# Value blocks in halves and projection turns in two parts, in an attention layer on one core

## The chip, the cores and the metric

One core of a Trainium2 chip runs the whole kernel. The metric is the device time of one execution in microseconds (us), and the time of a kernel is the median over its runs. Engines: PE is TensorE, DVE is VectorE, ACT is ScalarE, POOL is GpSimd, SP is SyncE, which issues the DMAs.

## The reference

One layer over x of shape (4, 1024, 128) in float32, 16 heads of 8 columns.

```python
q, k, v = (x @ W.T + b for the three projections), split into 16 heads of 8
scores = einsum('bqhd,bkhd->bhqk', q, k) / sqrt(8) + bias[h, k]      # a linear bias per head and key
out = einsum('bhqk,bkhd->bqhd', softmax(scores), v).reshape(4, 1024, 128)
x = layernorm(x + out @ Wo.T + bo)
x = layernorm(x + quantised(x) @ quantised(Wf).T + bf)               # 4-bit float in blocks of 32
```

## The kernel before

**Rows, half-slots and units.** A batch row b has 1024 tokens. Its 16 heads lie in 4 slots of 4, and each slot is worked off in two halves of 512 queries: h = 0 to 7 counts these half-slots. A half-slot has 16 units, k = 0 to 15. In each unit PE makes four products that write one PSUM bank each:

- two for the maxima, `max_half` (L572, bf16, 128 queries against 512 keys each). They belong to a unit 24 units ahead (LEAD), and together they fill one of two slots of two banks. DVE reduces such a slot, 128 x 1024, to one column of maxima (`take_pair`, L987) and raises max_taken; `max_half` of a unit waits until the reduction two units before is done.
- two for the scores, `exp_half` (L609, 128 keys against 512 queries). They go into a ring of three banks (4, 5 and 6), and ACT takes the exponential of each into SBUF (L940).

The order on PE within a unit is: first maxima product, first score product, second maxima product, second score product. Each score product first waits (`wait_bank`) until the work that had its bank three turns ago has been read. PE works through its instructions in this order.

**Values.** `weigh_values` (L625) multiplies the exponentials of one tile of 128 keys (kt = 0 to 7) with the values, in float32, for the four heads of the slot, each in 32 columns of the array, into bank 7. It stands behind the odd units only: kt = 0 to 5 at k = 5, 7, 9, 11, 13, 15, and kt = 6 and 7 at k = 1 and 3 of the next half-slot. Each is 4 heads of 512 queries; the profile shows two matmuls for each of the four. ACT copies bank 7 out at k = 3 (`copy_heads`, L875).

**Projection turns.** Seven kinds of work for the next batch row and for the tail of the row before take a bank of the scores' ring in passing, as a turn named "own", at k = 6 and k = 12 (OWN_AT), in the half-slots that `own_work` lists:

```python
return (False, not last, not first or n == 0, not last, not last, not first and n == 0, not first, False)[h]
```

h = 1 projects the queries (L641), h = 2 the attention's output (L661; in row 0 the turned weights), h = 3 the keys (L641), h = 4 the values (L650), h = 5 turns the quantised tiles (L672), and h = 6 is the linear layer (L681). Directly behind the two exponentials of the same unit ACT copies the bank (L837, L861, L842, L848, L853, L867). The order of turns in the ring (TURNS) is: the two scores of unit k, the own turn, the two scores of unit k + 1, and so on, so the first score product of unit k + 2 takes the bank of the own turn.

**DVE and POOL** do the layer norms and the quantisation of the row before between the reductions, at fixed units (h = 3, 4 and 7). In the last row the reductions end 24 units before the scores do, and from there on the ring has six banks.

Of the kernel before, what the change touches and what calls it, by code (L numbers as in the profile page):

```python
# [13 lines left out]
B, L, D = 4, 1024, 128  # L14
HEADS, HD = 16, 8
SLOTS = 4
HPS = HEADS // SLOTS
# [16 lines left out]
VW = 32  # L34
# [143 lines left out]
def layer(nc, x, xt, w_rows, w_t, row_consts, bv, bo, Wf, bf_, dw, da, bias_rows, one_rows, ident_f, ident_b,  # L178
# [8 lines left out]
    with ctx:  # L187
# [108 lines left out]
        def ring(b, h, kind, n):  # L296

            return psum[:, turn_bank(TURN_AT[b, h, kind, n]), :]
# [264 lines left out]
        def _(pe):  # L563
# [46 lines left out]
                                 q_stack[rows, slot, head // 2, qh * HALF:(qh + 1) * HALF], start=True, stop=True)\  # L610
                    .then_inc(scores_ready, 1)

            def weigh_values(b, h, kt):

                H = b * HALVES + h
                slot = h // 2

                pe.wait_ge(probs_ready, b * ROW_EXPS + h * EXPS + 2 * (4 * (kt // 2) + 3) + kt % 2 + 1)
                if kt == 0:
                    if h % 2 == 0:  # L620
                        pe.wait_ge(v_staged, b * SLOTS + slot + 1)
# [22 lines left out]
            def project_values(nb, dst, n):  # L644

                if nb > 0:
                    pe.wait_ge(x_loaded, 16 * nb)
                for t in range(KT // 2):
# [3 lines left out]
                mm.then_inc(v_ready, 1)  # L652

            def project_out(r, dst, tiles):
# [5 lines left out]
                for n, t in enumerate(range(*tiles)):  # L660
                    mm = nc.tensor.matmul(dst[:, n * 128:(n + 1) * 128],  # L661
                                          numer[:, t * 128:(t + 1) * 128], wT[:, 3, :], start=True, stop=True)
                mm.then_inc(o_ready, 1)

            def turn_quantised(r, dst, tiles):
# [5 lines left out]
                for n, t in enumerate(range(*tiles)):  # L671
                    mm = nc.tensor.transpose(flat_dst[:, n * 128:(n + 1) * 128], xq[:, t, :], idb[:, :])  # L672
                mm.then_inc(xqT_ready, 1)

            def linear(r, dst, tiles):
# [3 lines left out]
                for n, t in enumerate(range(*tiles)):  # L679
                    for part in range(3):  # L680
                        mm = nc.tensor.matmul(dst[:, n * 128:(n + 1) * 128],  # L681
                                              xqT[:, t * 128:(t + 1) * 128], wf_parts[:, part, :],
                                              start=(part == 0), stop=(part == 2))
                mm.then_inc(f_ready, 1)


            def keep_warm(bank):
# [67 lines left out]
                    project_values(0, psum[:, 1 - n, :], n)  # L755
            pe.wait_ge(v_copied, 2)

            def batch_row(b, first, last):
                nb, tb = b + 1, b - 1
                for h in range(HALVES):  # L760
                    for k in range(PAIRS):
                        mh, mk = ahead(h, k)
                        more = mh < HALVES or not last
                        if more:
                            mb, mh = (b, mh) if mh < HALVES else (nb, mh - HALVES)
                            if mk == 0 and mh % 2 == 0:
                                loads = mb + 1 if mh > 0 else mb
                                pe.wait_ge(stack_loaded[mh // 2], loads * 16 * 4)
                                if first and h == 0:
                                    pe.wait_ge(consts_rest, 16 * 6)  # L770
                        if k == 0:
                            pe.wait_ge(shift_loaded[h % 2], 32 * (b * SLOTS + h // 2 + 1))
                        for n in range(2):
                            if more:
                                max_half(mb, mh, mk, n)
                            wait_bank((b, h, "exp", 2 * k + n))
                            exp_half(b, h, k, n)
                        left = (0, 1) if last and h == HALVES - 1 else (1, 3)
                        if k in left:
                            if h > 0:  # L780
                                weigh_values(b, h - 1, KT - 2 + left.index(k))
                            elif not first:
                                weigh_values(tb, HALVES - 1, KT - 2 + left.index(k))
                        if k >= 5 and k % 2 == 1:
                            weigh_values(b, h, (k - 5) // 2)
                        if k in OWN_AT:
                            n = OWN_AT.index(k)
                            if own_work(b, h, n):
                                dst, half = ring(b, h, "own", n), (n * KT // 2, (n + 1) * KT // 2)
                                wait_bank((b, h, "own", n))  # L790
                                if h == 1:
                                    project(nb, dst, n, 0, q_ready)
                                if h == 2 and first:
                                    turn_weights(dst)
                                if h == 2 and not first:
                                    project_out(tb, dst, half)
                                if h == 3:
                                    project(nb, dst, n, 1, k_ready)
                                if h == 4:
                                    project_values(nb, dst, n)  # L800
                                if h == 5:
                                    turn_quantised(tb, dst, (0, KT))
                                if h == 6:
                                    linear(tb, dst, half)

            batch_row(0, True, False)
            for b in range(1, B - 1):
# [2 lines left out]
            pe.wait_ge(max_taken, TOTAL_HALVES * PAIRS)  # L810
            project_out(FIRST, psum[:, 0, :], LAST_TILES[FIRST])
            for kt in (KT - 2, KT - 1):
                weigh_values(B - 1, HALVES - 1, kt)
# [13 lines left out]
        def _(act):  # L827
# [103 lines left out]
            def batch_row(b, first, last):  # L931
                nb, tb = b + 1, b - 1
                for h in range(HALVES):
                    H = b * HALVES + h
                    for k in range(PAIRS):
# [8 lines left out]
                            copy_heads(b, h - 1)  # L944
                        if k == 3 and h == 0 and not first:
                            copy_heads(tb, HALVES - 1)
                        if k in OWN_AT:
                            n = OWN_AT.index(k)
# [694 lines left out]
```

## Time and profile before

| | |
|---|---|
| median of 3 runs | 738.69 us (738.32 to 740.1) |
| the profiled execution | 739.49 us, of which the span of the profile is 737.7 |
| PE busy | 665.9 us (90%) |
| DVE busy | 660.5 us (90%) |
| ACT busy | 596.0 us (81%) |
| POOL busy | 222.7 us (30%) |
| mean granted TensorE clock | 0.964 |

Times are from the span's start. A busy PE is modelled: the products of two row groups run side by side, and each record includes the time to fill the array, so it is not PE at its peak. An idle engine costs nothing unless it bounds the kernel. In rows of the order of time, the bracket at the end is the idle time before the instruction and what ended it.

### The profile page before, as it was taken

Reading aid. Unit: us, or ns where it says so; the run is one execution under the profiler, and the core shown is the slowest. Engines: PE = TensorE matmul, PEld = TensorE weight load, DVE = VectorE, ACT = ScalarE, POOL = GpSimd, SP = SyncE. Lnnn points to the kernel's source line nnn. Section 1 sums busy time; section 2 is a strip of 40 time slices with the busy share of each in tenths; the row PEclk is TensorE's granted clock in tenths of the full one; section 3 lists DMA queues with packets and bytes.
Section 4 is the critical chain, followed back from the end, with each engine's and each line's share of the span. In section 5 each row is a group of like instructions: output and inputs, shape, how many; then the busy total and the mean of one; then the engine's idle time right before and its main releaser. Section 6 shows DMA issues by size and latency. Waiting matters only on the chain.

```text
span 737.7 us, 12339 instructions
## 1 busy us (share of the span) xinstructions
PE 665.9 (90%) x4445; PEld 157.8 (21%) x4445; DVE 660.5 (90%) x829; ACT 596.0 (81%) x1137; POOL 222.7 (30%) x370
## 2 busy tenths in 40 slices
PE   8888899999999999999899999999899998899931
PEld 2311122221111121222211221222211121122220
DVE  4689799999999999999999999999999999996387
ACT  5767688888888888898888888898888888889910
POOL 4941610311012415450142414450142113330513
PEclk9969999999999999999999999999999999999965
DMA  3163003333041103342061103342051100000401
GB/s 89 46 168 78 13 16 101 101 75 86 16 116 51 30 16 102 101 101 59 16 144 52 31 16 102 101 100 60 17 116 52 44 2 17 16 16 17 122 21 29
DMA packets 35720, 45.30 MB, mean 61 GB/s; under 512 B 7774, under 2 KB 17893, under 8 KB 35660
## 3 DMA queue, kind: packets, MB, share of 16 engines
q1 hardware_dynamic: 35084, 44.38, 22.6%
q8 instruction: 35, 0.57, 0.3%
q10 hardware_dynamic: 576, 0.14, 0.1%
q14 instruction: 25, 0.20, 0.1%
HBM read 21.77 MB, written 22.74 MB: 60 GB/s over the span
## 4 chain that ended last, share of the span: by engine, by line
PE 46%; DVE 43%; issue 5%; ACT 3%; POOL 3%; POOLq 0%; DVEq 0%; ACTq 0%
DVE neg_max L987 35%; PE psum L572 18%; PE psum L625 17%; PE psum L609 4%; ACT probs L940 2%; PE psum L641 2%; DVE stats L1033 1%; PE psum L661 1%; PE psum L681 1%; PE psum L689 1%; DVE amax L1056 1%; POOL res L1487 1%; PE psum L650 1%; DVE shift_turned L995 1%; DVE moments L1039 0%
## 5 line engine op out<-in xcount | busy, mean ns | idle before, releaser
L987 DVE TENSOR_REDUCE neg_max<-psum 128x1 f32<-128x1024 f32 x488 | 577.4, 1216 | 31.0 <-PE psum L572 26.1
L940 ACT ACTIVATE probs<-psum 128x512 f32<-128x512 f32 x1024 | 533.6, 607 | 84.4 <-PE psum L609 84.0
L609 PE MATMUL psum<-q_stack,k_stack 53*128 53x512 bf16 x1024 | 332.4, 388 | 2.1
L572 PE MATMUL psum<-k_stack,q_stack 51*128 51x512 bf16 x976 | 292.5, 386 | 34.5 <-DVE neg_max L987 21.0
L625 PE MATMUL psum<-probs,v_stage 128*32 128x512 f32 x2048 | 274.9, 609 | 1.0 <-ACT probs L940 0.8
L572 PEld LDWEIGHTS psum<-k_stack,q_stack 51*128 51x128 bf16 x976 | 56.5, 95 | 348.7 <-DVE neg_max L987 279.5
L1342 POOL TENSOR_TENSOR shift_parts<-neg_max,zeros 128x16 bf16<-128x16 f32 x31 | 6.8, 220 | 346.3 <-DVE neg_max L987 346.0
L609 PEld LDWEIGHTS psum<-q_stack,k_stack 53*128 53x128 bf16 x1024 | 71.6, 94 | 84.3 <-ACT probs L940 78.9
L625 PEld LDWEIGHTS psum<-probs,v_stage 128*32 128x32 f32 x2048 | 40.5, 108 | 71.6 <-issue 55.6
L1370 POOL TENSOR_TENSOR v_stage<-v_full,bias_all 128x32 f32<-128x32 f32 x128 | 27.3, 254 | 0.0
L853 ACT ACTIVATE rest<-psum 128x1024 bf16<-128x1024 bf16 (+2 forms) x6 | 4.5, 743 | 25.2 <-PE psum L672 25.2
L1205 DVE CUSTOM_DVE_ANT_0 probs<-psum,probs 128x512 f32<-128x512 f32 x24 | 15.9, 687 | 8.2 <-ACT probs L921 8.1
L875 ACT ACTIVATE heads_sb<-psum 128x512 f32<-128x512 f32 x32 | 19.1, 597 | 3.9 <-PE psum L625 3.1
L1033 DVE BATCH_NORM_STATS2 stats<-res 128x6 f32<-128x128 f32 x64 | 14.6, 280 | 7.4 <-POOL res L1396 7.3
L672 PE MATMUL psum<-idb,rest 128*128 128x128 bf16 x32 | 3.3, 241 | 19.4 <-DVE rest L1146 19.4
L921 ACT ACTIVATE probs<-psum 128x512 f32<-128x512 f32 x24 | 13.5, 596 | 6.4 <-PE psum L713 6.1
L641 PE MATMUL psum<-xT,wT 128*128 128x512 f32 x32 | 18.0, 645 | 0.0
L1408 POOL TENSOR_TENSOR rstd<-var_eps,minus_half 128x8 f32<-128x8 f32 (+2 forms) x12 | 14.8, 1229 | 0.9
L1006 DVE RECIPROCAL denom<-denom 128x256 f32<-128x256 f32 (+1 forms) x3 | 6.8, 2282 | 8.1 <-DMA denom<-head_outputs 8.1
L1390 POOL TENSOR_TENSOR res<-res,x_res 128x1024 f32<-128x1024 f32 x3 | 7.1, 2357 | 18.8 <-ACT res L861 18.8
L1423 POOL TENSOR_TENSOR z<-q_full,inv 128x1024 f32<-128x1024 f32 x3 | 5.7, 1911 | 23.1 <-DVE inv L1087 23.1
L1443 POOL TENSOR_TENSOR z<-z,denom 128x1024 f32<-128x1024 f32 x3 | 7.1, 2354 | 18.7 <-DVE denom L1112 18.7
(123 smaller groups left out, 364.1 us busy)
## 6 DMA issues: line engine op xcount, KB each, us to landing
head_outputs<-heads_sb SPq DMA_DIRECT2D x32, 256.0 KB, 2.0
q_stack<-query_rows SPq DMA_DIRECT2D x30, 192.0 KB, 3.9
k_stack<-key_rows_scratch SPq DMA_DIRECT2D x30, 192.0 KB, 5.5
query_rows<-q_parts SPq DMA_DIRECT2D x18, 256.0 KB
key_rows_scratch<-k_parts SPq DMA_DIRECT2D x18, 256.0 KB
x_res<-in_x SPq DMA_DIRECT2D x4, 512.0 KB, 6.9
xT<-in_xt SPq DMA_DIRECT2D x3, 512.0 KB, 5.1
numer<-head_outputs SPq DMA_DIRECT2D x3, 512.0 KB, 4.8
```

The source lines that it names most:

```text
L572: mm = nc.tensor.matmul(max_slot(k)[:, kh, :], q_stack[rows, slot, head // 2, q0:q0 + 128], k_stack[rows, slot, head // 2, kh * 512:(kh + ...
L609: nc.tensor.matmul(ring(b, h, "exp", 2 * k + n), k_stack[rows, slot, head // 2, kt * 128:(kt + 1) * 128], q_stack[rows, slot, head // 2, q ...
L625: mm = nc.tensor.matmul(head_sum[32 * head:32 * head + VW, :], v_stage[:, slot, kt, head, :], probs[:, HPS * (kt // 2) + head, kt % 2, :], ...
L641: nc.tensor.matmul(dst, wT[:, w, :], xT[:, n * 512:(n + 1) * 512], start=True, stop=True)\
L875: nc.scalar.activation(heads_sb[:, h % 2, :], head_sum, ACT.Identity).then_inc(heads_copied, 1)
L921: nc.scalar.activation(lead_excess(m), lead_slot(m)[:, 1, :], ACT.Relu).then_inc(excess_ready, 1)
L940: nc.scalar.activation(probs[:, k, n, :], ring(b, h, "exp", 2 * k + n), ACT.Exp)\
L987: nc.vector.tensor_reduce(neg_max[:, h % 2, column:column + 1], max_slot(k), op=ALU.max, axis=AX.XY, negate=True).then_inc(max_taken, 1)
L1033: last = nc.vector.bn_stats(stats[:, t, :], res[:, t, :])
L1205: nc.vector.tensor_tensor_reduce(out=probs[:, m % PAIRS, 1, :], in0=lead_slot(m)[:, 0, :], in1=lead_excess(m), scale=-1.0, scalar=FLOAT_MA ...
L1370: last = nc.gpsimd.tensor_tensor(v_stage[:, slot, t, :, 0:HD], v_full[:, t, cols].rearrange("p (h d) -> p h d", d=HD), bias_all[:, 0, cols ...
L1408: nc.gpsimd.tensor_tensor(rstd[:, t], var_eps[:, t], minus_half[:, t], ALU.pow).then_inc(tail_g, 1)
```

## The change

Three things, all in the order of work on PE and ACT. The arithmetic is the same.

- **Values:** a block of one key tile is done in two halves of 256 queries, part 0 and part 1, behind successive units. kt = 1 to 5 now stand at k = 6 to 15, and kt = 6 and 7 at k = 0 to 3 of the next half-slot. kt = 0 stays whole at k = 5, and the last half-slot of all keeps its two whole blocks at k = 0 and 1.
- **Projection turns:** each own turn is done in two parts, part 0 behind unit k and part 1 behind unit k + 1 (k = 6 and 12). Projections of queries and keys split into 256 columns each; those made of tiles split their tiles. The turned weights of row 0 come as a whole with part 1.
- **Copies:** ACT copies the bank of an own turn behind the exponentials of unit k + 1 rather than of unit k.

The bank of a turn, the order of turns and what each `wait_bank` waits for are unchanged. The diff without the parts that repeat (project_values, project_out, turn_quantised and linear get the same `part` argument as project):

```diff
@@
-            def weigh_values(b, h, kt):
+            def weigh_values(b, h, kt, part):
...
+                cols = slice(0, HALF) if part is None else slice(part * HALF // 2, (part + 1) * HALF // 2)
...
-                    mm = nc.tensor.matmul(head_sum[32 * head:32 * head + VW, :],
+                    mm = nc.tensor.matmul(head_sum[32 * head:32 * head + VW, cols],
                                           v_stage[:, slot, kt, head, :],
-                                          probs[:, HPS * (kt // 2) + head, kt % 2, :],
-                                          start=(kt == 0), stop=(kt == KT - 1))
-                mm.then_inc(pv_done, 1)
+                                          probs[:, HPS * (kt // 2) + head, kt % 2, cols],
+                                          start=(kt == 0), stop=(kt == KT - 1 and part != 0))
+                if part != 0:
+                    mm.then_inc(pv_done, 1)
...
-            def project(nb, dst, n, w, ready):
+            def project(nb, dst, n, w, ready, part=None):
...
-                nc.tensor.matmul(dst, wT[:, w, :], xT[:, n * 512:(n + 1) * 512], start=True, stop=True)\
-                    .then_inc(ready, 1)
+                a, z = (0, 512) if part is None else (part * 256, (part + 1) * 256)
+                mm = nc.tensor.matmul(dst[:, a:z], wT[:, w, :], xT[:, n * 512 + a:n * 512 + z], start=True, stop=True)
+                if part != 0:
+                    mm.then_inc(ready, 1)
...
+            def own_part(b, h, n, part, first):
+
+                nb, tb = b + 1, b - 1
+                dst, half = ring(b, h, "own", n), (n * KT // 2, (n + 1) * KT // 2)
+                if part == 0:
+                    wait_bank((b, h, "own", n))
+                if h == 1:
+                    project(nb, dst, n, 0, q_ready, part)
+                if h == 2 and first and part == 1:
+                    turn_weights(dst)
+                if h == 2 and not first:
+                    project_out(tb, dst, half, part)
...
-                        left = (0, 1) if last and h == HALVES - 1 else (1, 3)
-                        if k in left:
-                            if h > 0:
-                                weigh_values(b, h - 1, KT - 2 + left.index(k))
-                            elif not first:
-                                weigh_values(tb, HALVES - 1, KT - 2 + left.index(k))
-                        if k >= 5 and k % 2 == 1:
-                            weigh_values(b, h, (k - 5) // 2)
-                        if k in OWN_AT:
...
+                        if last and h == HALVES - 1 and k < 2:
+                            weigh_values(b, h - 1, KT - 2 + k, None)
+                        elif h > 0 and k < 4 and not (last and h == HALVES - 1):
+                            weigh_values(b, h - 1, KT - 2 + k // 2, k % 2)
+                        elif h == 0 and k < 4 and not first:
+                            weigh_values(tb, HALVES - 1, KT - 2 + k // 2, k % 2)
+                        if k == 5:
+                            weigh_values(b, h, 0, None)
+                        if k > 5:
+                            weigh_values(b, h, (k - 4) // 2, k % 2)
+                        for part in range(2):
+                            if k - part in OWN_AT:
+                                n = OWN_AT.index(k - part)
+                                if own_work(b, h, n):
+                                    own_part(b, h, n, part, first)
...
@@ on ACT
-                        if k in OWN_AT:
-                            n = OWN_AT.index(k)
+                        if k - 1 in OWN_AT:
+                            n = OWN_AT.index(k - 1)
```

## Rows read from the trace of the kernel before

**Rows 1.** Groups of the page: engine, operation, count, busy us, mean ns, idle before
```profile
L987 DVE TENSOR_REDUCE neg_max<-psum 128x1 f32<-128x1024 f32 x488 | 577.4, 1216 | 31.0 <-PE psum L572 26.1
```

**Rows 2.** Window and busy us: PE, PEld, DVE, ACT, POOL; granted clock, DMA share, GB/s
```profile
230.00:405.00 175.00, 165.06 (x1155) 37.90 (x1155) 167.45 (x189) 151.84 (x291) 55.46 (x90) 1.00 0.26 67
```

**Rows 3.** Waits of DVE for PE: whole run, 230 to 405, before 65 us
```profile
DVE neg_max L987 <- PE psum L572: 26.1, 74, 1.6
...
DVE neg_max L987 <- PE psum L572: 6.3, 20, 0.5
...
DVE neg_max L987 <- PE psum L572: 3.3, 3, 1.6
```

**Rows 4.** Order of time, a plain stretch: start us, us, engine, line
```profile
244.46 0.39 PE L572 MATMUL psum<-k_stack,q_stack 51*128 51x512 bf16 x1
...
244.89 2.06 ACT L940 ACTIVATE probs<-psum 128x512 f32<-128x512 f32 x4 [0.33 <-PE psum L609]
...
245.11 0.39 PE L572 MATMUL psum<-k_stack,q_stack 51*128 51x512 bf16 x1
...
245.54 0.39 PE L609 MATMUL psum<-q_stack,k_stack 53*128 53x512 bf16 x1
...
245.86 1.06 PE L625 MATMUL psum<-probs,v_stage 128*32 128x512 f32 x8
...
246.86 0.39 PE L572 MATMUL psum<-k_stack,q_stack 51*128 51x512 bf16 x1
```

**Rows 5.** Order of time around a turn at k = 6 (queries)
```profile
239.47 1.13 PE L641 MATMUL psum<-xT,wT 128*128 128x512 f32 x2
...
240.53 0.39 PE L572 MATMUL psum<-k_stack,q_stack 51*128 51x512 bf16 x1
...
240.63 0.69 ACT L837 ACTIVATE q_full<-psum,row_sb 128x512 f32<-128x512 f32 x1 [0.18 <-PE psum L641]
...
240.75 0.38 PE L572 MATMUL psum<-k_stack,q_stack 51*128 51x512 bf16 x1
...
241.16 1.22 DVE L987 TENSOR_REDUCE neg_max<-psum 128x1 f32<-128x1024 f32 x1 [0.37 <-PE psum L572]
...
242.06 0.39 PE L609 MATMUL psum<-q_stack,k_stack 53*128 53x512 bf16 x1
...
242.70 3.62 DVE L987 TENSOR_REDUCE neg_max<-psum 128x1 f32<-128x1024 f32 x3 [0.31 <-PE psum L572]
```

**Rows 6.** A block of values, its second set (a window that begins between), a values' turn
```profile
302.08 1.07 PE L625 MATMUL psum<-probs,v_stage 128*32 128x512 f32 x8
...
302.53 0.61 PE L625 MATMUL psum<-probs,v_stage 128*32 128x512 f32 x4
...
303.61 1.16 PE L650 MATMUL psum<-wT,xT 128*128 128x128 f32 x8
...
304.81 0.60 ACT L848 ACTIVATE v_full<-psum 128x512 f32<-128x512 f32 x1 [0.21 <-PE psum L650]
```

**Rows 7.** DVE's waits: queries 237:253, outputs 258:273, values 303:316, quantised 322:330, linear 342:357
```profile
DVE neg_max L987 <- PE psum L572: 1.6, 5, 0.4
...
DVE neg_max L987 <- PE psum L572: 1.7, 5, 0.4
...
DVE neg_max L987 <- PE psum L572: 0.5, 2, 0.3
...
DVE neg_max L987 <- PE psum L572: 0.8, 2, 0.5
...
DVE neg_max L987 <- PE psum L572: 0.9, 3, 0.3
```

**Rows 8.** A step of the layer norm on DVE beside a turn of the keys
```profile
282.66 0.37 DVE L1039 BATCH_NORM_AGGREGATE moments<-stats 128x2 f32<-128x6 f32 x4
```

**Rows 9.** After a long wait of PE in the first batch row
```profile
86.75 0.39 PE L572 MATMUL psum<-k_stack,q_stack 51*128 51x512 bf16 x1 [2.26 <-DVE neg_max L987]
...
87.28 1.46 PE L625 MATMUL psum<-probs,v_stage 128*32 128x512 f32 x8
```

More of the change, by code:

```diff
@@ L635, in turn_weights, with project_values @@
                 nc.tensor.transpose(dst[:, 0:128], wf_z, idf[:, :]).then_inc(wf_ready, 1)
-            def project(nb, dst, n, w, ready):
+            def project(nb, dst, n, w, ready, part=None):
                 if nb > 0:
                     pe.wait_ge(x_loaded, 16 * nb)
-                nc.tensor.matmul(dst, wT[:, w, :], xT[:, n * 512:(n + 1) * 512], start=True, stop=True)\
-                    .then_inc(ready, 1)
-            def project_values(nb, dst, n):
+                a, z = (0, 512) if part is None else (part * 256, (part + 1) * 256)
+                mm = nc.tensor.matmul(dst[:, a:z], wT[:, w, :], xT[:, n * 512 + a:n * 512 + z], start=True, stop=True)
+                if part != 0:
+                    mm.then_inc(ready, 1)
+            def project_values(nb, dst, n, part=None):
                 if nb > 0:
                     pe.wait_ge(x_loaded, 16 * nb)
-                for t in range(KT // 2):
+                for t in range(KT // 2) if part is None else range(part * KT // 4, (part + 1) * KT // 4):
                     t0 = (n * KT // 2 + t) * 128
@@ L651, in project_values, with project_out @@
                                           start=True, stop=True)
-                mm.then_inc(v_ready, 1)
-            def project_out(r, dst, tiles):
+                if part != 0:
+                    mm.then_inc(v_ready, 1)
+            def project_out(r, dst, tiles, part=None):
                 if isinstance(r, int) and r >= FIRST:
@@ L659, in project_out, with turn_quantised @@
                     pe.wait_ge(tail_g, g_tail(r, "attended"))
-                for n, t in enumerate(range(*tiles)):
+                a, z = tiles if part is None else (tiles[0] + part * KT // 4, tiles[0] + (part + 1) * KT // 4)
+                for t in range(a, z):
+                    n = t - tiles[0]
                     mm = nc.tensor.matmul(dst[:, n * 128:(n + 1) * 128],
                                           numer[:, t * 128:(t + 1) * 128], wT[:, 3, :], start=True, stop=True)
-                mm.then_inc(o_ready, 1)
-            def turn_quantised(r, dst, tiles):
+                if part != 0:
+                    mm.then_inc(o_ready, 1)
+            def turn_quantised(r, dst, tiles, part=None):
                 if isinstance(r, int) and r >= FIRST:
@@ L670, in turn_quantised, with linear @@
                 flat_dst = dst.bitcast(BF16)
-                for n, t in enumerate(range(*tiles)):
+                a, z = tiles if part is None else (tiles[0] + part * KT // 2, tiles[0] + (part + 1) * KT // 2)
+                for t in range(a, z):
+                    n = t - tiles[0]
                     mm = nc.tensor.transpose(flat_dst[:, n * 128:(n + 1) * 128], xq[:, t, :], idb[:, :])
-                mm.then_inc(xqT_ready, 1)
-            def linear(r, dst, tiles):
+                if part != 0:
+                    mm.then_inc(xqT_ready, 1)
+            def linear(r, dst, tiles, part=None):
                 pe.wait_ge(xqT_copied, r + 1)
@@ L678, in linear @@
                     pe.wait_ge(wf_split, WF_STEPS)
-                for n, t in enumerate(range(*tiles)):
-                    for part in range(3):
+                a, z = tiles if part is None else (tiles[0] + part * KT // 4, tiles[0] + (part + 1) * KT // 4)
+                for t in range(a, z):
+                    n = t - tiles[0]
+                    for w in range(3):
                         mm = nc.tensor.matmul(dst[:, n * 128:(n + 1) * 128],
-                                              xqT[:, t * 128:(t + 1) * 128], wf_parts[:, part, :],
-                                              start=(part == 0), stop=(part == 2))
-                mm.then_inc(f_ready, 1)
+                                              xqT[:, t * 128:(t + 1) * 128], wf_parts[:, w, :],
+                                              start=(w == 0), stop=(w == 2))
+                if part != 0:
+                    mm.then_inc(f_ready, 1)
             def keep_warm(bank):
@@ L756, in _ @@
             pe.wait_ge(v_copied, 2)
+            def own_part(b, h, n, part, first):
[9 more added lines that the diff above has]
+                    project_out(tb, dst, half, part)
+                if h == 3:
+                    project(nb, dst, n, 1, k_ready, part)
+                if h == 4:
+                    project_values(nb, dst, n, part)
+                if h == 5:
+                    turn_quantised(tb, dst, (0, KT), part)
+                if h == 6:
+                    linear(tb, dst, half, part)
             def batch_row(b, first, last):
@@ L786, in batch_row @@
-                        if k in OWN_AT:
-                            n = OWN_AT.index(k)
[L788 to L804, printed above, removed]
+                        if last and h == HALVES - 1 and k < 2:
[4 more added lines that the diff above has]
+                            weigh_values(tb, HALVES - 1, KT - 2 + k // 2, k % 2)
@@ L812, in _ @@
             for kt in (KT - 2, KT - 1):
-                weigh_values(B - 1, HALVES - 1, kt)
+                weigh_values(B - 1, HALVES - 1, kt, None)
             pe.wait_ge(probs_ready, TOTAL_HALVES * EXPS)
@@ L946, in batch_row @@
                             copy_heads(tb, HALVES - 1)
-                        if k in OWN_AT:
-                            n = OWN_AT.index(k)
+                        if k - 1 in OWN_AT:
+                            n = OWN_AT.index(k - 1)
                             if own_work(b, h, n):
```

## The prediction

> **What bounds the kernel now.** I read the page's busy shares first, then its groups of instructions, then busy times and waits of a stretch in the middle, then the order of time. The shares (in the table above) leave it open: PE and DVE are equal. PE's is modelled from overlapping records, so the order of time has to decide. The largest group is 488 reductions of 1.216 us on DVE [rows 1].
>
> In 230 to 405 us, one batch row, DVE is busy 167.45 of 175 us, PE 165.06, ACT 151.84 [rows 2]. DVE is idle for PE 6.3 us there, in 20 waits [rows 3]: 173.8 of 175 are DVE's own steps and waits for a product that came late. So DVE sets the pace, and work on PE counts only by what it does to those 6.3 us (26.1 in the whole run, 3.3 of them before 65 us [rows 3]).
>
> The order of time shows how PE feeds DVE. Call k a unit, M0 and M1 its two products for the maxima (L572), E0 and E1 its two score products (L609). In the plain stretch three reductions take 3.62 us, 1.207 each [rows 5]. In a unit without values M0 and E0 start together at 244.46, M1 and E1 0.22 later, and PE waits for a reduction until 245.11. In a unit with values the block starts at 245.86 and the next unit at 246.86 [rows 4]: 0.31 or so from E1 to the block, 1.00 for it. The pair costs PE 0.44 + 1.53 = 1.97 us, DVE 2.41. PE has 0.44 to spare per pair and can't save it up: there are two slots for maxima.
>
> A whole projection turn takes 1.06 (239.47 to 240.53 [rows 5]), between a unit without and a unit with values. It makes the two following reductions 0.37 and 0.31 late [rows 5], 0.68 in all; at k = 6 another 0.24 stands before them (both turns of one half-slot: 1.6 us in 5 waits [rows 7]), 0.92. The waits consist of these. From own_work I count 34 turns: 7, 11, 11 and 5 in the four rows, 33 of them while reductions run.
>
> **Values in halves.** 14 of 16 units of a half-slot now have half a block. A block is two sets of four products, and the second starts 0.45 after the first (302.08, 302.53 [rows 6]). A set streams in 0.45; the block has 1.00 - 0.90 = 0.10 of its own. Half a block: 1.00 - 0.45 = 0.55. The unit costs PE 0.22 + 0.31 + 0.55 = 1.08 us, under DVE's 1.207: in plain stretches it is hidden behind the reductions. PE's slack falls from 0.22 to 0.13 per unit. Without any fixed part the half would be 0.50; above I take 0.65 (eight products of 128 columns take 1.16, only some hundredths more than two of 512, so the fixed part hangs little on their number [rows 6]). From 0.68 on PE would bound every unit.
>
> The rows show 0.09 lost going into a block (0.31 against 0.22) and 0.10 coming out. The Trainium skill (TensorEngine Tiling (Array Packing), Key Properties) says that a change of tiling mode drains TensorE, and the change doubles these switches. By that rule the loss comes back with each half, as in my 1.08; without it the unit would be 0.98. The trace agrees so far.
>
> **The turn in two parts.** A part alone is 1.06 - 0.45 = 0.61. It stands right behind a half block, part 0 in unit k and part 1 in k + 1. Half block and part together are 1.16, or 1.05 if the step between them costs nothing; I take 1.10 (0.90 are the streams alone).
>
> **The bank, copied one unit later.** This decides. The scores' ring has three banks, and E0 of unit k + 2 takes the one of the turn. Before, ACT copied it ahead of unit k + 1's scores: done at 240.63 + 0.69 = 241.32, 0.74 us before that E0 at 242.06 [rows 5]. Now the copy needs part 1, at the end of unit k + 1. From the start of unit 6:
> - unit 7 starts at 0.53 + 1.10 = 1.63, unit 8 at 3.26; there M0 goes out.
> - The copy starts 0.10 after PE is through with the turn (240.63 against 240.53 [rows 5]); with rounding 3.37. ACT is free: an exponential starts 0.43 after M0 (244.89 against 244.46), four at 0.49 and the last 0.59 make 2.06 [rows 4], so unit 7's second ends at 1.63 + 0.43 + 0.49 + 0.59 = 3.14.
> - The copy takes 0.69: 4.06. E0 comes 0.06 behind its bank (released 244.89 + 0.59 = 245.48, start 245.54 [rows 4]): 4.12.
> - M1 is queued behind E0, and the reduction needs it. It starts 0.41 after M1 (241.16 against 240.75 [rows 5]): 4.53.
> - It is due at 3 x 1.207 = 3.62. DVE idles 0.91, and 0.09 at the next unit (1.08 + 0.22 + 0.41 against 0.41 + 1.21): 1.00.
>
> The same sum for the kernel before gives 0.44, and 0.64 with the 0.20 by which ACT holds the E1 at 245.54; measured 0.68. At k = 6 the whole block of k = 5 stands first, and unit 6 starts 1.53 - 1.21 = 0.32 late: 1.32, against 0.92.
>
> **The sum, in us.** Queries and keys: +0.40 at k = 6 (4 turns with no other DVE step beside them), +0.32 at k = 12 (6): 3.5. Values and outputs: copy 0.60 [rows 6], so 1.23 and 0.91; two such turns wait 1.7 now [rows 7], 0.96 and 0.70: some +0.28 (4) and +0.21 (4): 2.0. In h = 3 of two rows, two DVE steps of 0.37 lie beside the turn at k = 6 [rows 8], which costs nothing today; they cover at most 0.74 of 1.32, at least nothing. I take 0.85 left, twice: 1.7. In h = 4 of two rows both turns together cost 0.5 today [rows 7] where 1.7 would stand without such cover; I take half of the increase and the loss of some cover, 0.5 each: 1.0. Quantised tiles (3 turns): parts of some 0.3, unit 8 at 2.70, the copy 0.3 later, 1.03 long, E0 at 4.10, idle 1.3 against 0.8 [rows 7]: 1.6. Linear (5 turns in reach of reductions; all 12 products in 0.84): unit 8 at 2.90, E0 at 3.75, idle 0.96 and 0.64 against 0.9 for both [rows 7]: 3 x 0.38 + 2 x 0.29 = 1.7. The one turn of the weights, 0. In six half-slots without a turn a single wait of 0.23 at k = 6 goes, which an E1 held by ACT makes: -1.4. Turns together: +10.1.
>
> Behind 676 us there are no reductions. ACT needs four exponentials, two units, in 1.97 us at 0.49 each, as much as PE's pair. At 1.08 a unit PE is 0.1 late in 18 units: +1.8. For the stretches before 105 us in which PE is behind at the half clock, half a us. Sum +12.4. The profiled execution took 739.49, so 751.9; the median of 738.69 lies 0.8 lower: **751.1 us**, 1.7% slower.
>
> **Rivals.**
> - *Forecast*: E0 waits for the copy and holds M1, and each turn costs DVE 1.0 to 1.3 us: 744 to 760. Chance 0.66.
> - *No transitions*: half block and part run at the pace of their streams, 0.90. E0 comes 0.40 sooner, 33 x 0.40 = 13.2 off the sum, and the 1.8 of the end: 751.1 - 15 = 736. For it: weights load early in the rows. Against it: 0.10 to 0.15 is lost behind every block and turn. Break-even is at 0.94 (33 x 0.32 + 1.8 = 12.4). With the cases beside it, within 0.3% of before: 0.08; below: 0.02.
> - *The copy is covered*: faster. Place: E0 of unit k + 2; it decides when the bank is free 0.86 us sooner (3.26 against 4.12). A turn then costs 0.1 at most: 26.1 - 3.3 - 33 x 0.1 = 19.5 off, 2.3 on for the end and the half clock: 721. For it: PE's load is even now. Against it: part 1 ends as unit 8 begins, and the copy alone is 0.69. The half of it would still be faster. 0.08.
> - *Half blocks are dear*: above 0.68 PE bounds everything. At 0.75 a unit is 1.28: 0.07 x 14 x 31 = 30, and 33 x 2 x 0.2 = 13 at the turns: 794. Against it: the bound of 0.65, which gives 751 + 33 x 0.2 + 2 = 760. 0.12.
> - *The clock falls*: at 86.75 PE had been idle 2.26 us, and the block at 87.28 took 1.46 [rows 9] against 1.07. If each wait of 0.86 at E0 did that to one pair of units, 34 x 0.8 = 27 more: 778. Against it: PE waits in every pair at a granted clock of 1.00 [rows 2, 4]. 0.04. The Trainium skill (TensorE: Matmul & The Clock Gate, A second HAM failure mode) tells of such swings from short idle times between groups that cycle through PSUM banks; the row of 230 to 405 us has such idle times and no swing.
>
> **How the numbers follow.** Range 741 to 763: below, the forecast with a good part of the second rival; above, the bound of 0.65 with a dearer end. Some 0.1 is left on each side. A measurement of this kernel tells 0.3% (2.2 us) from nothing. Slower: 0.66 + 0.12 + 0.04 = 0.82; within 0.3%: 0.08; faster: 0.02 + 0.08 = 0.10.
>
> **What would show it.** In plain stretches a reduction every 1.2 us, as before. At each turn: the E0 two units on waits for ACT's copy (L837, L842, L848, L861, L867), and DVE then waits once for 0.9 to 1.2 where it waited two or three times for 0.2 to 0.5. DVE's idle time for L572 goes from 26 to some 36 us; ACT's for L609 grows too. It is wrong if the copy ends before PE comes to that E0, or if plain reductions stand more than 1.25 apart.

## The result, and the profile after

| | before | after |
|---|---|---|
| median | 739.39 us (4 runs) | 759.64 us (758.38 to 761.87, 4 runs) |
| ratio to before | | 1.0272, 95% interval 1.0253 to 1.0291 |
| span of the profiled execution | 737.7 us | 756.6 us |
| DVE busy; idle for L572 | 660.5; 26.1 us | 650.6; 50.1 us |
| mean granted TensorE clock | 0.964 | 0.964 |

The change makes the kernel 2.7% slower. The forecast was 751.1 us, 1.7% slower, with a range of 741 to 763. Line numbers have moved: reductions are L1010, values L626, projections of queries and keys L644, their copies L860 and L865.

The page's groups of the changed kernel, to stand beside [rows 1]:

```profile
L1010 DVE TENSOR_REDUCE neg_max<-psum 128x1 f32<-128x1024 f32 x488 | 569.2, 1212 | 53.0 <-PE psum L572 50.1
L626 PE MATMUL psum<-probs,v_stage 128*32 128x256 f32 (+1 forms) x3808 | 321.1, 409 | 0.7 <-ACT probs L963 0.6
L644 PE MATMUL psum<-xT,wT 128*128 128x256 f32 (+1 forms) x56 | 23.6, 506 | 0.0
```

DVE idles 24.0 us longer for PE [rows 3], but its reductions are busy 8 us less than in [rows 1], though their number and form are the same. A record of 1.216 us overlaps the next where reductions run back to back, so a smaller sum means that they stand closer together. The kernel has got slower at one place and faster at another, and the forecast knew only of the first. It had DVE's idle time at some 36 us, not 50.1, and ACT's wait for score products (L609) growing; that wait fell, from 84.0 to 70.6 us.

A turn at k = 6 (queries) in the order of time of the changed kernel, to stand beside [rows 5]:

```profile
239.28 0.39 PE L609 MATMUL psum<-q_stack,k_stack 53*128 53x512 bf16 x1
...
239.81 0.64 PE L626 MATMUL psum<-probs,v_stage 128*32 128x256 f32 x8
...
240.38 0.70 PE L644 MATMUL psum<-xT,wT 128*128 128x256 f32 x2
...
241.02 0.39 PE L609 MATMUL psum<-q_stack,k_stack 53*128 53x512 bf16 x1
...
241.66 1.23 DVE L1010 TENSOR_REDUCE neg_max<-psum 128x1 f32<-128x1024 f32 x1 [0.51 <-PE psum L572]
...
242.75 0.39 PE L572 MATMUL psum<-k_stack,q_stack 51*128 51x512 bf16 x1
242.86 0.69 ACT L860 ACTIVATE q_full<-psum,row_sb 128x512 f32<-128x512 f32 x1 [0.32 <-PE psum L644]
...
243.60 0.39 PE L609 MATMUL psum<-q_stack,k_stack 53*128 53x512 bf16 x1 [0.46 <-ACT q_full L860]
...
244.06 3.64 DVE L1010 TENSOR_REDUCE neg_max<-psum 128x1 f32<-128x1024 f32 x3 [1.18 <-PE psum L572]
```

Unit 6 starts at 239.28, unit 7 at 241.02, unit 8 at 242.75. Its M0 goes, and then PE waits for ACT's copy (242.86 to 243.55) until 243.60. DVE idles 0.51 and 1.18 us, 1.69 for the turn; the forecast had 1.32. At k = 12 it is 0.35 and 1.18.

Half a block takes 0.57 (239.81 to 240.38) and a part of the turn 0.64 (240.38 to 241.02). A part standing behind a half block saves nothing.

DVE makes one transpose for the shift rows in each half-slot, always at k = 10. The distance between two of them is the length of a half-slot, from k = 10 to k = 10; below it is named by the half-slot in which it ends. First the kernel before, then the changed one:

```profile
186.92 0.20 DVE L995 STREAM_TRANSPOSE shift_turned<-shift_parts 128x32 bf16<-128x32 bf16 x1
206.30 0.20 DVE L995 STREAM_TRANSPOSE shift_turned<-shift_parts 128x32 bf16<-128x32 bf16 x1
225.68 0.20 DVE L995 STREAM_TRANSPOSE shift_turned<-shift_parts 128x32 bf16<-128x32 bf16 x1
246.24 0.20 DVE L995 STREAM_TRANSPOSE shift_turned<-shift_parts 128x32 bf16<-128x32 bf16 x1
```
```profile
189.79 0.20 DVE L1018 STREAM_TRANSPOSE shift_turned<-shift_parts 128x32 bf16<-128x32 bf16 x1
208.12 0.20 DVE L1018 STREAM_TRANSPOSE shift_turned<-shift_parts 128x32 bf16<-128x32 bf16 x1
226.46 0.20 DVE L1018 STREAM_TRANSPOSE shift_turned<-shift_parts 128x32 bf16<-128x32 bf16 x1
247.62 0.20 DVE L1018 STREAM_TRANSPOSE shift_turned<-shift_parts 128x32 bf16<-128x32 bf16 x1
```

Without a turn a half-slot fell from 19.38 to 18.34 us. The next one, with the first turn of h = 1, went from 20.56 to 21.16. In a half-slot without a turn DVE's reductions stand in these groups, before and after:

```profile
187.05 13.08 DVE L987 TENSOR_REDUCE neg_max<-psum 128x1 f32<-128x1024 f32 x11
```
```profile
189.91 18.29 DVE L1010 TENSOR_REDUCE neg_max<-psum 128x1 f32<-128x1024 f32 x16
```

Less the 1.22 of the last record, that is 1.186 us from one start to the next before, and 1.138 after.

From the first transpose of the whole run to the last it is 639.5 us before and 653.6 after (+14.1). What stands behind the last is 60.8 and 65.0 us (+4.2), and the rest, 0.6, is in front. That front stretch took 37.3 to 40.5 us in the profiles of the twelve kernels, with the granted clock of 20 to 42 us between 0.96 and 0.77, so its 0.6 says nothing of the change.

So there are two questions. What held the plain half-slots at 19.38 us, if not DVE? And which part of the change costs at the turns: the parts, the late copy, or both?

### The profile page after: what moved, and what is told of

Read it like the earlier page. It is cut to its first block, busy times and chain, and to the rows that moved or that the text cites. A ratio compares the mean times of both kernels' runs of the same rounds, so it can differ in the third digit from the quotient of the medians.

```text
span 756.6 us, 15909 instructions
## 1 busy us (share of the span) xinstructions
PE 674.8 (89%) x6229; PEld 183.3 (24%) x6229; DVE 650.6 (86%) x829; ACT 615.7 (81%) x1137; POOL 222.9 (29%) x370
## 4 chain that ended last, share of the span: by engine, by line
DVE 50%; PE 40%; ACT 5%; POOL 2%; issue 2%; DMA 1%; POOLq 0%; SPq 0%; DVEq 0%; ACTq 0%
DVE neg_max L1010 43%; PE psum L626 15%; PE psum L572 12%; PE psum L609 4%; PE psum L644 3%; DVE stats L1056 1%; PE psum L668 1%; PE psum L654 1%; PE psum L694 1%; ACT probs L963 1%; DVE amax L1079 1%; PE psum L703 1%; POOL res L1510 1%; ACT q_full L860 1%; ACT k_full L865 1%
## 5 line engine op out<-in xcount | busy, mean ns | idle before, releaser
L963 ACT ACTIVATE probs<-psum 128x512 f32<-128x512 f32 x1024 | 552.5, 600 | 79.5 <-PE psum L609 70.6
L1010 DVE TENSOR_REDUCE neg_max<-psum 128x1 f32<-128x1024 f32 x488 | 569.2, 1212 | 53.0 <-PE psum L572 50.1
L572 PE MATMUL psum<-k_stack,q_stack 51*128 51x512 bf16 x976 | 303.3, 386 | 33.1 <-DVE neg_max L1010 20.8
L609 PE MATMUL psum<-q_stack,k_stack 53*128 53x512 bf16 x1024 | 313.9, 386 | 15.0 <-ACT k_full L865 2.8
L626 PE MATMUL psum<-probs,v_stage 128*32 128x256 f32 (+1 forms) x3808 | 321.1, 409 | 0.7 <-ACT probs L963 0.6
L626 PEld LDWEIGHTS psum<-probs,v_stage 128*32 128x32 f32 x3808 | 75.1, 108 | 199.0 <-ACT probs L963 152.4
L572 PEld LDWEIGHTS psum<-k_stack,q_stack 51*128 51x128 bf16 x976 | 56.8, 94 | 243.4 <-DVE neg_max L1010 185.8
L609 PEld LDWEIGHTS psum<-q_stack,k_stack 53*128 53x128 bf16 x1024 | 58.9, 94 | 42.3 <-ACT probs L963 15.3
L644 PE MATMUL psum<-xT,wT 128*128 128x256 f32 (+1 forms) x56 | 23.6, 506 | 0.0
L944 ACT ACTIVATE probs<-psum 128x512 f32<-128x512 f32 x24 | 13.2, 596 | 5.4 <-PE psum L727 5.2
L1413 POOL TENSOR_TENSOR res<-res,x_res 128x1024 f32<-128x1024 f32 x3 | 7.1, 2359 | 26.3 <-ACT res L884 26.3
L1419 POOL TENSOR_TENSOR res<-res,x_res 128x1024 f32<-128x1024 f32 x3 | 7.1, 2360 | 25.0 <-ACT res L890 25.0
L1466 POOL TENSOR_TENSOR z<-z,denom 128x1024 f32<-128x1024 f32 x3 | 7.1, 2364 | 21.4 <-DVE denom L1135 21.4
```

What stands on the lines that cost most here:

```text
L572: mm = nc.tensor.matmul(max_slot(k)[:, kh, :], q_stack[rows, slot, head // 2, q0:q0 + 128], k_stack[rows, slot, head // 2, kh * 512:(kh + ...
L609: nc.tensor.matmul(ring(b, h, "exp", 2 * k + n), k_stack[rows, slot, head // 2, kt * 128:(kt + 1) * 128], q_stack[rows, slot, head // 2, q ...
L626: mm = nc.tensor.matmul(head_sum[32 * head:32 * head + VW, cols], v_stage[:, slot, kt, head, :], probs[:, HPS * (kt // 2) + head, kt % 2, ...
L644: mm = nc.tensor.matmul(dst[:, a:z], wT[:, w, :], xT[:, n * 512 + a:n * 512 + z], start=True, stop=True)
L944: nc.scalar.activation(lead_excess(m), lead_slot(m)[:, 1, :], ACT.Relu).then_inc(excess_ready, 1)
L963: nc.scalar.activation(probs[:, k, n, :], ring(b, h, "exp", 2 * k + n), ACT.Exp)\
```

## The experiments

Each was timed against the kernel before on the same chip (medians of before 738.4 to 738.6 us), the fifth in a single run.

### 1. The halves alone

The changed kernel with each turn whole and its copy at once, as before.

```diff
-                        for part in range(2):
-                            if k - part in OWN_AT:
-                                n = OWN_AT.index(k - part)
-                                if own_work(b, h, n):
-                                    own_part(b, h, n, part, first)
+                        if k in OWN_AT:
+                            n = OWN_AT.index(k)
+                            if own_work(b, h, n):
+                                own_part(b, h, n, None, first)
@@ on ACT
-                        if k - 1 in OWN_AT:
-                            n = OWN_AT.index(k - 1)
+                        if k in OWN_AT:
+                            n = OWN_AT.index(k)
```

> Values in halves as in the change, the projection turns whole and copied at once as before. Theory A (ring loop): the plain pair of units of the kernel before is held at 2.40 us by a loop through the ring of score banks (a light unit's E0, its exponential, the next unit's E1 that waits for that bank, then the whole block), and DVE's own pace is 1.13 us a reduction. Half blocks break the loop: plain reductions follow each other every 1.13 to 1.15 us, half-slots without a turn take 18.9 instead of 19.4 us, and the turns cost DVE 0.8 to 1.0 us each, about as before. Time 725 to 732 us. Theory B (DVE's pace is 1.207 us, as the prediction had it): plain stretches are as before, time 736 to 742 us.

726.86 us, ratio 0.9847 (0.9831 to 0.9863). Theory A. Transposes around two half-slots without a turn, then around one with:

```profile
179.82 0.20 DVE L1017 STREAM_TRANSPOSE shift_turned<-shift_parts 128x32 bf16<-128x32 bf16 x1
198.17 0.20 DVE L1017 STREAM_TRANSPOSE shift_turned<-shift_parts 128x32 bf16<-128x32 bf16 x1
216.51 0.20 DVE L1017 STREAM_TRANSPOSE shift_turned<-shift_parts 128x32 bf16<-128x32 bf16 x1
236.67 0.20 DVE L1017 STREAM_TRANSPOSE shift_turned<-shift_parts 128x32 bf16<-128x32 bf16 x1
```

18.34 us without a turn, the same as in the changed kernel, and less than the expected 18.9. The halves alone are worth 11.6 us; everything else in the change costs 33.

### 2. The parts and the late copy, with whole blocks

The changed kernel with the value blocks of before: `weigh_values` whole at k = 1, 3 and the odd k from 5.

> Whole value blocks as before, the projection turns in two parts with the copy one unit later. Both theories: unit 8 starts 3.3 us after unit 6, the copy is through at 4.1, E0 and M1 go at 4.2, and a turn costs DVE 1.2 to 1.4 us instead of 0.68 to 0.92: time 752 to 759 us. If the waits come from the half blocks instead, 739 to 743.

780.22 us, ratio 1.0564 (1.0538 to 1.0589), well above what was expected. The turn at k = 6 of the queries, from the start of unit 6:

```profile
245.15 0.39 PE L572 MATMUL psum<-k_stack,q_stack 51*128 51x512 bf16 x1
...
248.77 0.69 ACT L858 ACTIVATE q_full<-psum,row_sb 128x512 f32<-128x512 f32 x1 [0.94 <-PE psum L644]
249.51 0.39 PE L609 MATMUL psum<-q_stack,k_stack 53*128 53x512 bf16 x1 [0.46 <-ACT q_full L858]
...
249.97 2.36 DVE L1008 TENSOR_REDUCE neg_max<-psum 128x1 f32<-128x1024 f32 x2 [1.79 <-PE psum L572]
...
252.54 1.23 DVE L1008 TENSOR_REDUCE neg_max<-psum 128x1 f32<-128x1024 f32 x1 [0.22 <-PE psum L572]
```

DVE idles 1.79 and 0.22 us, 2.01, and 0.23 ahead of the turn. Part 1 stands behind the whole block of k = 7 here: the copy begins 3.62 behind the start of unit 6, and E0 goes at 4.36. The half-slots without a turn are at 19.38 again.

### 3. The late copy alone

The kernel before, with one edit, on ACT.

```diff
-                        if k in OWN_AT:
-                            n = OWN_AT.index(k)
+                        if k - 1 in OWN_AT:
+                            n = OWN_AT.index(k - 1)
```

> The kernel before, with nothing changed but the copy of a turn's bank, which ACT makes one unit later. The copy then stands behind unit 7's exponentials, from 3.1 to 3.8 us after the start of unit 6, and E0 of unit 8, ready at 3.1, goes at 3.85: the turn costs 0.2 to 0.4 us more than before, 33 times. Time 746 to 752 us. If only the parts cost and not the late copy, 738 to 741.

756.45 us, ratio 1.0247 (1.0228 to 1.0267): 18 us for moving one copy, more than expected. The start of unit 6, the copy of its turn and what the copy releases:

```profile
243.04 0.39 PE L572 MATMUL psum<-k_stack,q_stack 51*128 51x512 bf16 x1
...
246.04 0.69 ACT L837 ACTIVATE q_full<-psum,row_sb 128x512 f32<-128x512 f32 x1
246.17 0.39 PE L572 MATMUL psum<-k_stack,q_stack 51*128 51x512 bf16 x1
...
246.78 0.39 PE L609 MATMUL psum<-q_stack,k_stack 53*128 53x512 bf16 x1 [0.23 <-ACT q_full L837]
246.79 0.39 PE L572 MATMUL psum<-k_stack,q_stack 51*128 51x512 bf16 x1
...
247.24 2.36 DVE L987 TENSOR_REDUCE neg_max<-psum 128x1 f32<-128x1024 f32 x2 [0.74 <-PE psum L572]
```

The bank had been ready for more than 1.3 us when the copy began: ACT was at unit 7's exponentials. PE stops at the E0 of unit 8 for 0.61 us, and DVE waits 0.74 where it waited 0.31 [rows 5], and 0.21 more further on. From the start of unit 6 the copy begins at 3.00 and E0 goes at 3.74; with the turn in two parts as well (version 2) it is 3.62 and 4.36, and the kernel takes 780.22 us. So where the value blocks are whole, the two parts cost 24 us on top of the late copy.

### 4. The maxima ahead of the waiting E0

The changed kernel, with one more edit on PE.

```diff
+                        behind_own = k - 2 in OWN_AT and own_work(b, h, OWN_AT.index(k - 2))
+                        if more and behind_own:
+                            max_half(mb, mh, mk, 0)
+                            max_half(mb, mh, mk, 1)
                         for n in range(2):
-                            if more:
+                            if more and not behind_own:
                                 max_half(mb, mh, mk, n)
```

> The changed kernel, but in the unit in which E0 waits for the copy both maxima products go to PE ahead of it. If it is only that M1 stands behind E0, DVE's wait of 1.18 us at each turn goes: time 725 to 735. If the wait stops PE as a whole and the next unit is late by it, the wait only moves on by one unit, less the 0.4 us or so by which a product may be late: time 748 to 756.

758.81 us, ratio 1.0272 (1.0252 to 1.0292), the same as the change. DVE's waits at the turn of the queries:

```profile
243.25 1.23 DVE L1014 TENSOR_REDUCE neg_max<-psum 128x1 f32<-128x1024 f32 x1 [0.51 <-PE psum L572]
244.99 1.22 DVE L1014 TENSOR_REDUCE neg_max<-psum 128x1 f32<-128x1024 f32 x1 [0.51 <-PE psum L572]
246.94 2.36 DVE L1014 TENSOR_REDUCE neg_max<-psum 128x1 f32<-128x1024 f32 x2 [0.73 <-PE psum L572]
```

1.75 in all, where it was 0.51 + 1.18 = 1.69. It isn't that M1 stands behind E0. PE as a whole stops, and the time that M1 no longer loses is lost in the next unit.

### 5. Half of the values' work, nothing split

The kernel before, but key tiles 1 to 7 weigh only the first 256 queries of a half-slot. The other 256 queries lack those tiles, so it is not the whole layer; it only tells what sets the pace.

```diff
+                cols = slice(0, HALF if kt == 0 else HALF // 2)
...
-                    mm = nc.tensor.matmul(head_sum[32 * head:32 * head + VW, :],
+                    mm = nc.tensor.matmul(head_sum[32 * head:32 * head + VW, cols],
```

> The kernel before, whole blocks in the odd units, but key tiles 1 to 7 weigh only the first 256 of the 512 queries: 7 of 8 blocks do half of their work, and the second half of the queries lacks those tiles. It tells what sets the pace in plain stretches without splitting anything. Theory A (ring loop): the loop of a pair falls from 0.43 + 0.59 + 0.06 + 0.32 + 1.00 = 2.40 to about 1.97 us, so DVE sets the pace: plain reductions follow each other every 1.13 to 1.15 us, half-slots without a turn take about 18.7 us, and the turns cost hardly anything. Time 695 to 712 us. Theory B (DVE's own pace is 1.207): only the waits of 26 us go, plain stretches keep 1.20: 713 to 720 us.

720.96 us in a single run (738.6 before). The pace is as theory A has it: the half-slots without a turn take 18.32 us, though every block still stands whole behind an odd unit.

```profile
180.00 0.20 DVE L996 STREAM_TRANSPOSE shift_turned<-shift_parts 128x32 bf16<-128x32 bf16 x1
198.32 0.20 DVE L996 STREAM_TRANSPOSE shift_turned<-shift_parts 128x32 bf16<-128x32 bf16 x1
216.64 0.20 DVE L996 STREAM_TRANSPOSE shift_turned<-shift_parts 128x32 bf16<-128x32 bf16 x1
```

The time of the whole is above the expected 695 to 712. The half-slot with turns from 236.2 to 255.1 us, at a clock of 1.00, takes 18.85 instead of 20.87; but later ones did not gain (22.71 where 21.61 stood, in h = 3). PE has less work here, and its granted clock is lower in stretches that ran at 1.00 before, as here (busy us of PE, PEld, DVE, ACT, POOL; then the clock, 0.70, a mean of its two levels):

```profile
262.00:272.00 10.00, 7.84 (x42) 1.46 (x38) 9.17 (x23) 6.40 (x13) 0.00 (x0) 0.70 0.51 159
```

The mean of the whole is 0.915, against 0.964 before. What it cost in all was not separated.

### 6. The halves and the late copy, turns whole

The changed kernel, but with the whole turn at unit k (the PE edit of the first experiment, without that on ACT).

> Halves as in the change and the copy one unit later as in the change, but each turn whole at unit k. It separates the two-part turn from the late copy. If the late copy is all that costs, the parts change nothing: unit 7 starts 2.16 us after unit 6, unit 8 at 3.27, ACT copies from 3.67 to 4.36 behind unit 7's exponentials, E0 goes at 4.42 (4.32 in the changed kernel): 757 to 763 us. If the two parts with their extra transitions cost, most of the 33 us between the halves alone (726.9) and the change goes away: 730 to 745.

762.18 us, ratio 1.0303 (1.0279 to 1.0327); the changed kernel's is 1.0272 (1.0253 to 1.0291). The two intervals overlap: with half blocks the two parts cost nothing, and what they may gain is the 2.5 us between the medians. DVE's waits for the same turn are 0.94 + 0.74 = 1.68, and the copy again stands behind unit 7's exponentials:

```profile
240.87 0.39 PE L572 MATMUL psum<-k_stack,q_stack 51*128 51x512 bf16 x1
...
243.67 1.23 DVE L1009 TENSOR_REDUCE neg_max<-psum 128x1 f32<-128x1024 f32 x1 [0.94 <-PE psum L572]
...
244.44 0.69 ACT L859 ACTIVATE q_full<-psum,row_sb 128x512 f32<-128x512 f32 x1
...
245.64 3.64 DVE L1009 TENSOR_REDUCE neg_max<-psum 128x1 f32<-128x1024 f32 x3 [0.74 <-PE psum L572]
```

The copy begins 3.57 behind the start of unit 6 (240.87), and in the changed kernel, where it waits for part 1 on PE, 3.58. That is why the parts cost nothing here. Against the halves alone it is 35 us for the place of the copy on ACT.

### 7 and 8. The turns at other units

Two versions of the halves alone, with one line changed each.

```diff
-OWN_AT = (6, 12)
+OWN_AT = (4, 12)
```

> Halves alone (726.9 us), with the first turn of a half-slot at k = 4, which has no values, instead of k = 6, where PE is already 0.5 us late from the whole block of k = 5. PE: unit 4 takes 1.58 and unit 5 1.53 us, against 2.26 for DVE's two reductions: the turn costs DVE some 0.3 to 0.5 us instead of 0.9. 18 turns: 718 to 724 us. If ACT, which copies the heads at k = 3 and then the turn at k = 4, holds the score ring instead: 726 to 735.

725.42 us (720.05 to 728.82), ratio 0.9804 (0.9755 to 0.9853): no clear gain over 726.86, where 718 to 724 was expected. By the transposes, half-slots h = 2 to 4 took 19.8, 21.2 and 20.6 us instead of 20.4, 21.4 and 21.5, but h = 5 took 21.6 instead of 20.7.

```diff
-OWN_AT = (6, 12)
+OWN_AT = (9, 14)
```

> Halves alone (726.9 us), with the turns at k = 9 and 14 instead of 6 and 12. PE makes up 0.03 to 0.1 us a unit on DVE, so at k = 9 less is left of the lateness of k = 5 and the first turn is cheaper by 0.1 to 0.3 us: 722 to 727 us. If the lateness is not made up within a few units, no change.

734.70 us (10 runs, 730.8 to 739.0), ratio 0.9934 (0.9909 to 0.9959). Worse than at 6 and 12, so what was expected is refuted. By the transposes it is h = 3 and 4 of the two middle rows (5.0 us together) and h = 2 of the first (3.6) that got longer. Why stays open: later turns also shift what POOL and DVE do with their results.

### 9. E1 behind the block

The kernel before; in odd units from k = 5 on, E1 goes to PE behind the block.

```diff
+                        e1_last = more and k % 2 == 1 and k > 3
...
                             if n == 0 or not e1_last:
                                 wait_bank((b, h, "exp", 2 * k + n))
                                 exp_half(b, h, k, n)
...
+                        if e1_last:
+                            wait_bank((b, h, "exp", 2 * k + 1))
+                            exp_half(b, h, k, 1)
```

> The kernel before, nothing split and turns as before, but in the odd units from k = 5 on the second score product (E1) goes to PE behind the whole value block instead of ahead of it. PE's work and its unevenness stay; only the block no longer stands behind an E1 that waits for the exponential of the unit before. Ring loop theory: the loop of 2.40 us a pair opens, plain pairs take 2.26 to 2.32 us, half-slots without a turn 18.4 to 18.8 instead of 19.38 us, turns cost as before: 720 to 731 us. If the gain of the halves came from PE's load being even, nothing is gained: 737 us or more, as the scores come later.

757.64 us, ratio 1.0255 (1.0226 to 1.0283). The expectation failed: half-slots without a turn take 19.55 us. The order of time shows that the loop has not been opened but has moved by one product:

```profile
208.95 0.39 PE L609 MATMUL psum<-q_stack,k_stack 53*128 53x512 bf16 x2
...
209.38 2.06 ACT L945 ACTIVATE probs<-psum 128x512 f32<-128x512 f32 x4 [0.34 <-PE psum L609]
...
210.03 0.39 PE L609 MATMUL psum<-q_stack,k_stack 53*128 53x512 bf16 x1
...
210.35 1.06 PE L625 MATMUL psum<-probs,v_stage 128*32 128x512 f32 x8
...
211.35 0.10 PEld L609 LDWEIGHTS psum<-q_stack,k_stack 53*128 53x128 bf16 x2 [0.84 <-ACT probs L945]
```

From the product at 208.95 the exponential starts 0.43 later and takes 0.59. The E0 of the odd unit takes its bank at 210.03, the block follows 0.32 behind, and 1.00 later, at 211.35, the next round begins: 2.40 us again. In both orders the score ahead of a block takes the bank of the first score sent behind the block before, three turns back, and so the loop stays. Why the turns got dearer here as well stays open.

### 10. The halves, with the first turn at k = 4 except in h = 5

```diff
+def own_at(h):
+    return (6, 12) if h == 5 else (4, 12)
```

(and own_at(h) in the place of OWN_AT, in version 1.)

> Halves alone with the first turn at k = 4 instead of 6 in all half-slots but h = 5, where the turn at k = 4 came ahead of the quantised tiles and the half-slot took 21.6 instead of 20.7 us. If that is all that kept the turn at k = 4 from gaining, three half-slots get 0.9 us back each: 720 to 724 us; if the clock or POOL's chain decides, 724 to 728 us.

**717.34 us, ratio 0.9697 (0.9664 to 0.9730)**, faster than all others, 3.0% faster than before and below the expected 720 to 724. In h = 5 of the three rows in question it takes 20.6, 20.6 and 20.5 us where version 7 took 21.6, 21.6 and 23.0. Unit 4 is the only one without values, and no whole block stands before it. From the transpose in h = 1 to that in h = 2 it takes 19.80 us, against 20.87 before and 22.40 in the changed kernel:

```profile
237.86 0.20 DVE L1018 STREAM_TRANSPOSE shift_turned<-shift_parts 128x32 bf16<-128x32 bf16 x1
257.66 0.20 DVE L1018 STREAM_TRANSPOSE shift_turned<-shift_parts 128x32 bf16<-128x32 bf16 x1
```

## Why the prediction was right and where not

**The late copy: right, and with half blocks it is the whole loss.** The chain is there term by term. PE is through with unit 7's part at 3.47 (forecast 3.26), ACT copies from 3.58 (3.37) to 4.27, E0 goes at 4.32 (4.12) and the reduction 0.46 later (0.41). Versions 3 and 6 show that the place of the copy on ACT alone is enough for it, with 18 us on the kernel before and 35 on the halves.

**M1 behind E0: wrong as the cause of DVE's wait.** It is so in the order of time, but version 4 takes it away and gains nothing. What costs is that PE stops for 0.85 us behind the M0 of unit 8.

**The turn's size: too small, 1.32 and 1.00 against 1.69 and 1.53.** Three terms of it. Half block and part together take 0.57 + 0.64 = 1.21, not 1.10: nothing is saved between them, which with 0.05 more at M1 makes the chain 0.25 longer. Unit 6 starts 0.54 behind the end of the reduction that frees its slot (started at 237.54, over at 238.74), not 0.32. And for k = 12 I let PE start level with DVE. It had gained only 0.02 to 0.1 us per unit since the first turn (1.107 a unit against DVE's pace), and unit 12, at 248.03, was still 0.33 behind the reduction that frees its slot. I had named the smaller slack and did not carry it into the second turn. These give 0.47 and 0.58 more per turn, less 0.09 each for the wait at the unit behind, which did not come.

**Plain stretches "hidden behind the reductions": wrong.** This was the step on which the reading of the kernel before rested. I took the 1.207 us of three reductions in 3.62 [rows 5] for DVE's own pace. It was that of a loop, whose terms all stand in [rows 4]: from E0 of a light unit (244.46) 0.43 to its exponential, 0.59 for that, 0.06 to the E1 that takes its bank (245.54), 0.32 to the block, 1.00 for it: 2.40 us a pair. DVE's own pace is 1.13 (16 in 18.29 us in the changed kernel, (18.29 - 1.22) / 15 = 1.138). DVE lost 0.07 us a unit, in waits too short to be listed: the page has 31.0 us of idle time before the reductions, of which only 26.1 are in the waits for L572 [rows 1], and in the trace 112 gaps under 0.1 us make up 4.9. I had even used the terms of the loop, as the 0.20 by which ACT holds an E1, and booked 1.4 us for it in all. It is 1.04 us in a plain half-slot without a turn. The half blocks shorten the loop to 0.43 + 0.59 + 0.06 + 0.32 + 0.57 = 1.97 us for two units, under DVE's 2.26. The rival to look for was that the halves gain something of their own; none of mine did.

**The end: 4.2 us, forecast 1.8.** The halves alone show 2.8 there. Of the other 1.4 the late copy makes some 1.0: that stretch is 61.7 us with the late copy alone (60.8 before), and 64.6 with halves and late copy (63.5 without the late copy). The last turn, at k = 12 of h = 6, lies in it. The rest was not separated.

**The transitions.** A unit with a half block is 1.107 us, the forecast was 1.08, with both losses paid anew. The Trainium skill (TensorEngine Tiling (Array Packing), Key Properties) says that a change of mode drains TensorE. The trace agrees as far as it goes: it shows 0.57 for a half of a block of 1.00, and 0.64 for a half of a turn of 1.06, which is enough for the rival without transitions to fall. No run separates the drain from other costs of starting a piece.

**The clock.** It stayed at 0.964, as it was. In version 5, where PE has less to do, the mean is 0.915.

**The total.** Two errors of opposite sign partly cancelled: the gain in plain stretches was missed, and the loss at the turns was put too low by more. From the transposes, five half-slots without a turn gained 4.8 us, and the other 26 lost 19.0 on balance: 14.1 in all, where the forecast had 10.1. Without the gain of those five alone the median would be 764, above the range of 741 to 763. That the time lies within it is in part luck.

## What to carry to other kernels

Before an engine's busy share is taken for the bound, the pitch of its instructions in an undisturbed stretch should be set against the shortest pitch anywhere in the trace, and each loop through a buffer ring should be summed by its terms. Here a mean pitch of 1.19 to 1.20 us against 1.13 was the sign, and a gap of a tenth of a microsecond is in no list of waits.

A copy that frees a ring's bank belongs ahead of all work that does not free it as early. Moving it one unit back cost 18 to 35 us here, while the split of the work that fills the bank gained next to nothing with half blocks and cost 24 us with whole ones. If work is spread out, its release must not move with it.

## What the runs showed of the hardware

- A reduction of 128 x 1024 from PSUM is recorded with 1.216 us, but in a row they start 1.13 us apart.
- Half of a float32 block of four column groups takes 0.57 us against 1.00 for the whole, and half of a full-width product 0.64 against 1.06, so 0.14 to 0.22 is paid anew with each piece.
- TensorE's granted clock was 1.00 from 230 to 405 us with PE busy 165 of 175 us, and was 0.70 in a stretch of 10 us of version 5 with PE busy 7.84.
